# Folding a short convolution into TensorE products, a one-function softplus, and norms spread through DRAM

## The diff under test

- The convolution of chunks 2, 3 and 4 is computed from x on TensorE: the projection weights are turned, multiplied with diagonal matrices of the taps, and four products on shifted columns of x are added up in PSUM. Chunks 0, 1, 5, 6 and 7 keep the taps on VectorE, and chunk 5 has the three columns ahead of it projected by themselves.
- Softplus is one ScalarE function, written to the tile of the decay, instead of Abs, Exp, Ln and a VectorE operation.
- The sigmoids of the gates are 0.5 (1 + tanh(x/2)); the factors go into the weights and into D. Tanh is taken with the silu table or the sigmoid table, whichever is loaded.
- For the first 4, 6, 6 and 5 chunks of the four norms the variance is written as four strips of 128 columns, the inverse deviation is computed on 128 columns, stored to DRAM and read back to all partitions.
- The first part of x and the identity matrix change queues.
- The orders of all engines and of the PSUM banks are other ones (left out below).

```diff
+FOLDED = (2, 3, 4,)
+DIRECT = tuple(c for c in range(CHUNKS) if c not in FOLDED)
+SPREAD = (4, 6, 6, 5)
...
+        rstd_rows = [t[:, 0:P] for t in sq]
...
+        folded = decay[:, CHUNKS - 1].rearrange("p h (t n) -> p h t n", t=TAPS)
+        diagonals = decay[:, CHUNKS - 2].rearrange("p h (t n) -> p h t n", t=TAPS)
...
@@ sync
             sp.dma_start(w_in[:, 0:INNER], w_in_t[:, 0:INNER]).then_inc(small_in, 16)
+            sp.dma_start(whole[:, :, first], x_in[:, :, first]).then_inc(x_first, 16)
...
+            def keep_rstd(n):
+                def of(c):
+                    sp.wait_ge(rstd_done[n], c + 1)
+                    if c > 1:
+                        sp.wait_ge(norm_spread[n][c % 2], 16 * (c // 2))
+                    sp.dma_start(norm_rows_kept[n, c], rstd_rows[c][0:P:STRIP, :]).then_inc(norm_kept[n][c % 2], 16)
+                return of
+
+            def spread_rstd(n):
+                def of(c):
+                    sp.wait_ge(norm_kept[n][c % 2], 16 * (c // 2 + 1))
+                    sp.dma_start(rstd[c], norm_rows_kept[n, c].rearrange("s n -> (s n)").unsqueeze(0).broadcast_to([P, CHUNK])
+                                 ).then_inc(norm_spread[n][c % 2], 16)
+                return of
...
@@ tensor
+            def turn_rows(_):
...
+                    last = mm(out[:, h * P:(h + 1) * P], w_in[:, h * P:(h + 1) * P], ident)
...
+            def fold(_):
...
+                    mm(out, w_rows[:, h], diagonals[:, h].rearrange("p t n -> p (t n)")).then_inc(folds_ready, 1)
+
+            def convolve_x(c):
...
+                    out = in_chunk(take(("conv", c, h), xconv_done, 2 * c + h + 1))
+                    for shift in range(TAPS):
+                        skip_first = shift if c == 0 else 0
+                        last = mm(out[:, :, skip_first:], folded[:, h, HALO - shift],
+                                  whole[:, :, c * SPAN + skip_first - shift:(c + 1) * SPAN - shift],
+                                  shift == 0, shift == HALO, True)
+                    last.then_inc(conv_ready, 1)
...
@@ variance
-                    mm(take(("var", n, c), var_read[n], c + 1), mean_w[:, :], sq[c]).then_inc(var_ready[n], 1)
+                    out = take(("var", n, c), var_read[n], c + 1)
+                    if c < SPREAD[n]:
+                        for s in range(STRIPS):
+                            last = mm(out[strip(s), 0:P], mean_w[:, 0:STRIP], sq[c][:, s * P:(s + 1) * P], True, True, True)
+                    else:
+                        last = mm(out, mean_w[:, :], sq[c])
+                    last.then_inc(var_ready[n], 1)
...
@@ scalar
             def table(name):
+                if name == "tanh":
+                    name = loaded[0] if loaded[0] in ("silu", "sigmoid") else "sigmoid"
...
+                    elif name == "softplus":
+                        nc.scalar.preload_act_table(ACT.Softplus)
...
             def conv_silu(c):
...
+                    if c in FOLDED:
+                        act.wait_ge(conv_ready, 2 * FOLDED.index(c) + h + 1)
+                        nc.scalar.activation(xconv[:, c, h, :], psum_of("conv", c, h), ACT.Silu,
+                                             bias=vec[:, V_CONV_B + h:V_CONV_B + h + 1]).then_inc(xconv_done, 1)
...
-            def log_exp(c):
-                table("log")
...
+            def steps(c):
+                table("softplus")
                 for h in range(HALVES):
                     act.wait_ge(dt_ready, c * 2 + h + 1)
+                    nc.scalar.activation(decay[:, c, h, :], psum_of("dt", c, h), ACT.Softplus,
+                                         bias=vec[:, V_B_DT + h:V_B_DT + h + 1]).then_inc(dt_sum, 1)
...
             def inv_std ...
-                    nc.scalar.activation(rstd[c], psum_of("var", n, c), ACT.Ln, bias=eps[:, 0:1]).then_inc(var_read[n], 1)
+                    var = psum_of("var", n, c)
+                    out = rstd[c]
+                    if c < SPREAD[n]:
+                        var, out = var[:, 0:P], rstd_rows[c]
+                    nc.scalar.activation(out, var, ACT.Ln, bias=eps[:, 0:1]).then_inc(var_read[n], 1)
                     act.wait_ge(var_read[n], c + 1)
-                    nc.scalar.activation(rstd[c], rstd[c], ACT.Exp, scale=-0.5).then_inc(rstd_done[n], 1)
+                    nc.scalar.activation(out, out, ACT.Exp, scale=-0.5).then_inc(rstd_done[n], 1)
...
-                nc.scalar.activation(r[c], psum_of("fr", c), ACT.Sigmoid).then_inc(r_done, 1)
+                nc.scalar.activation(r[c], psum_of("fr", c), ACT.Tanh, scale=0.5).then_inc(r_done, 1)
...
@@ vector
+            tt(diagonals ..., ident ..., vec[:, V_CONV_W:...] ..., ALU.mult).then_inc(diagonals_made, 1)
...
+            def keep_folds(_):
+                for h in range(HALVES):
+                    dve.wait_ge(folds_ready, h + 1)
+                    nc.vector.tensor_copy(folded[:, h].rearrange("p t n -> p (t n)"), psum_of("fold", h)).then_inc(folds_made, 1)
...
-            def total(c):
...
-                    stt(out=decay[:, c, h, :], in0=psum_of("dt", c, h), scalar=minus_b_dt[:, h:h + 1], in1=state[:, c, h, :],
-                        op0=ALU.max, op1=ALU.add).then_inc(dt_sum, 1)
```

More of the change, by code:

```diff
@@ L182, in build @@
             [sem(f"{n}{m + 1}") for m in range(4)] for n in ("sq_done", "var_ready", "var_read", "rstd_done"))
+        norm_kept, norm_spread = (
+            [[sem(f"{n}{m + 1}_{odd}") for odd in range(2)] for m in range(4)] for n in ("norm_kept", "norm_spread"))
         ffn_ready, y2_done, x2_done = sem("ffn_ready"), sem("y2_done"), sem("x2_done")
@@ L203, in pipeline @@
             turns = [(place, n, CHUNKS - len(places) + i) for n, (_, places) in enumerate(work)
-                     for i, place in enumerate(places)]
+                     for i, place in enumerate(places) if place is not None]
             for _, n, c in sorted(turns):
@@ L236, in spread_gates @@
                              ).then_inc(gates_spread[c], 16)
+            def keep_rstd(n):
[11 more added lines that the diff above has]
+                return of
+            keep_rstd1, keep_rstd2, keep_rstd3, keep_rstd4 = (keep_rstd(n) for n in range(4))
+            spread_rstd1, spread_rstd2, spread_rstd3, spread_rstd4 = (spread_rstd(n) for n in range(4))
             def store(c):
@@ L240, in store @@
                 sp.dma_start(out_t[:, bass.ts(c, CHUNK)], result[c]).then_inc(stored, 16)
-            pipeline((keep_gates, (0, 2, 4, 6, 7, 10, 12, 14)), (spread_gates, (1, 3, 5, 8, 9, 11, 13, 15)),
-                     (store, (16, 17, 18, 19, 20, 21, 22, 23)))
+            pipeline((keep_rstd1, (14, 17, 20, 21, None, None, None, None)),
+                     (spread_rstd1, (15, 19, 22, 23, None, None, None, None)),
+                     (keep_rstd2, (24, 26, 28, 30, 32, 34, None, None)),
+                     (spread_rstd2, (25, 27, 29, 31, 33, 35, None, None)),
+                     (keep_rstd3, (36, 38, 40, 42, 43, 46, None, None)),
+                     (spread_rstd3, (37, 39, 41, 44, 45, 48, None, None)),
+                     (keep_rstd4, (47, 51, 53, 54, 58, None, None, None)),
+                     (spread_rstd4, (49, 52, 55, 57, 61, None, None, None)),
+                     (keep_gates, (0, 2, 3, 6, 8, 10, 12, 16)), (spread_gates, (1, 4, 5, 7, 9, 11, 13, 18)),
+                     (store, (50, 56, 59, 60, 62, 63, 64, 65)))
             sp.wait_ge(stored, 16 * CHUNKS)
@@ L268, in take @@
                 return bank[at]
+            def turn_rows(_):
+                pe.wait_ge(small_in, 16)
+                pe.wait_ge(ident_in, 16)
+                out = take("rows", rows_made, 1)
+                for h in range(HALVES):
+                    last = mm(out[:, h * P:(h + 1) * P], w_in[:, h * P:(h + 1) * P], ident)
+                last.then_inc(rows_ready, 1)
+            def fold(_):
+                pe.wait_ge(rows_made, 1)
+                pe.wait_ge(diagonals_made, 1)
+                for h in range(HALVES):
+                    out = take(("fold", h), folds_made, h + 1)
+                    mm(out, w_rows[:, h], diagonals[:, h].rearrange("p t n -> p (t n)")).then_inc(folds_ready, 1)
+            def convolve_x(c):
+                at = FOLDED.index(c)
+                if c == 0:
+                    pe.wait_ge(x_first, 16)
+                if c > 1:
+                    pe.wait_ge(x_rest, 16)
+                for h in range(HALVES):
+                    if at == 0:
+                        pe.wait_ge(folds_made, h + 1)
+                    out = in_chunk(take(("conv", c, h), xconv_done, 2 * c + h + 1))
[5 more added lines that the diff above has]
+                    last.then_inc(conv_ready, 1)
             def project(c):
+                at = DIRECT.index(c)
                 if c == 0:
@@ L273, in project @@
                     pe.wait_ge(x_first, 16)
-                if c == 2:
+                if c > 1:
                     pe.wait_ge(x_rest, 16)
+                if c == AFTER_FOLDED:
```

(151 more changed lines are left out.)

99 lines of the change are left out of this document (28 added, 71 removed).

## The computation

```python
xz = einsum('blh,ih->bli', x, W_in); x_proj, z = split(xz, 2)        # 256 inner channels
x_conv = silu(causal_depthwise_conv(x_proj, conv_w) + conv_b)        # 4 taps
x_ssm = x_conv @ W_x.T                                               # Bm, Cm (16 each), dt_in (256)
dt = softplus(dt_in @ W_dt.T + b_dt)
alpha = sigmoid(dt * 0.1)
B_gate, C_gate = sigmoid(mean(Bm)), sigmoid(mean(Cm))
gated = (1 - alpha) * B_gate * x_conv
h = scan(h = clip(alpha, 0.01, 0.99) * h_before + gated)
out = ((h * C_gate + D * x_conv) * silu(z)) @ W_out.T
x = layernorm(x + out)
x = layernorm(x + fp8(x / input_scale) * input_scale @ (weight_fp8 * weight_scale).T + bias)
q, k, v = x @ Wq.T + bq, x @ Wk.T + bk, x @ Wv.T + bv
x = layernorm(x + softmax(-0.5 * max(|q - k|^2, 0)) @ v)
xr, xk = mu_r * x + (1 - mu_r) * x_prev, mu_k * x + (1 - mu_k) * x_prev
x = layernorm(x + sigmoid(xr @ W_r.T) * (relu(xk @ W_k.T)^2 @ W_v.T))
```

## The kernel as it stood

| | |
|---|---|
| time, median of 3 runs | 244.6 us (243.23 to 244.63) |
| profiled execution: its time, its span | 244.94 us, 243.1 us |
| mean granted TensorE clock of the span | 0.979 of full speed |
| busy: TensorE, VectorE, ScalarE | 200.8, 208.9, 212.5 us |
| ScalarE, softplus: Abs L500, Exp L504, Ln L507, 16 each | 10.1, 9.2, 9.2 us |
| ScalarE, projection copies: L479 and L480, 16 each | 9.8, 12.7 us |
| ScalarE, halo copies L474, 14 | 2.4 us |
| ScalarE, table loads, 25 of 1.283 us | 32.0 us |
| ScalarE, gate sigmoid of 128 columns L514, 8 | 2.1 us |
| VectorE, 128x1024 operation of two tensors (L689), one | 1.217 us |
| VectorE, copy of 128x256 out of PSUM (L627), one | 0.416 us |
| TensorE, one of two 512-column products back to back | 0.86 us |
| TensorE, variance products (512 columns), 64 records | 34.7 us |
| TensorE, gate means (128 columns, four 32-row strips), 128 records | 5.1 us |
| DMA: gates' spreads, 256 KB each, to landing | 3.2 and 3.8 us |
| chain that ended last, by engine | ScalarE 60%, VectorE 19%, TensorE 14% |

### Profiler output for the unedited kernel

One profiled execution on the slowest core, in us unless ns is written; L12 is line 12 of the kernel. 1 busy time (PEld: TensorE's weight loads), 2 busy tenths in 40 slices (PEclk: granted clock), 3 DMA queues, 4 the chain that ended last, 5 costly groups with the idle time before them and its releaser, 6 DMA issues.

```text
span 243.1 us, 3948 instructions
## 1 busy us (share of the span) xinstructions
PE 200.8 (83%) x1466; PEld 94.7 (39%) x1466; DVE 208.9 (86%) x361; ACT 212.5 (87%) x359; POOL 0.2 (0%) x4
## 2 busy tenths in 40 slices
PE   0999968599947696398498998999989988989991
PEld 0464422144322242143135475435354555545330
DVE  1399979989999999989989999999999497699653
ACT  2559999999999999998369896899999897998994
POOL 0000000000000000000000000000000000000000
PEclk9999999979999999979889999999999999999999
DMA  6910000320204202202000000000001101000004
GB/s 178 382 51 0 1 1 3 93 81 25 62 0 105 69 3 88 86 1 88 1 0 3 3 3 0 3 0 0 4 0 43 47 3 46 3 0 0 33 31 155
DMA packets 12866, 10.29 MB, mean 42 GB/s; under 512 B 864, under 2 KB 11552, under 8 KB 12848
## 3 DMA queue, kind: packets, MB, share of 16 engines
q1 hardware_dynamic: 11664, 9.51, 12.4%
q10 hardware_dynamic: 1184, 0.53, 0.8%
HBM read 7.91 MB, written 2.13 MB: 41 GB/s over the span
## 4 chain that ended last, share of the span: by engine, by line
ACT 60%; DVE 19%; PE 14%; issue 3%; DMA 2%; ACTq 0%; DVEq 0%
PE psum L251 14%; ACT L456 5%; ACT silu_z L538 4%; ACT silu_z L540 4%; ACT L458 4%; ACT state L500 4%; ACT silu_z L531 4%; ACT decay L523 4%; ACT xconv L494 4%; ACT state L504 3%; ACT state L507 3%; ACT state L480 3%; ACT silu_z L488 3%; ACT xp L479 2%; DMA xT<-x_t 2%
## 5 line engine op out<-in xcount | busy, mean ns | idle before, releaser
L251 PE MATMUL psum<-silu_z,mean_w 128*128 128x512 f32 x64 | 34.7, 633 | 8.7 <-ACT silu_z L531 8.7
L251 PE MATMUL psum<-xT,w_in 128*128 128x512 f32 x64 | 32.9, 650 | 9.9 <-DMA xT<-x_t 6.2
L670 DVE SCALAR_TENSOR_TENSOR state<-xp,vec,state 128x512 f32<-128x512 f32 x48 | 32.5, 744 | 5.1 <-ACT state L480 5.1
L251 PE MATMUL psum<-xconv,comb 128*128 128x512 f32 x64 | 30.8, 630 | 5.5 <-ACT xconv L494 4.5
L538 ACT ACTIVATE silu_z<-psum,eps 128x512 f32<-128x512 f32 x32 | 22.0, 687 | 7.2 <-PE psum L251 7.0
L251 PEld LDWEIGHTS psum<-xT,w_in 128*128 128x128 f32 x64 | 12.1, 204 | 26.5 <-issue 16.6
L251 PE MATMUL psum<-state,w 128*128 128x512 f32 x32 | 17.0, 657 | 6.5 <-DVE state L729 4.2
L251 PEld LDWEIGHTS psum<-xconv,comb 128*128 128x128 f32 x64 | 12.3, 199 | 23.0 <-issue 14.0
L540 ACT ACTIVATE silu_z<-silu_z 128x512 f32<-128x512 f32 x32 | 20.2, 630 | 1.0
L251 PEld LDWEIGHTS psum<-silu_z,mean_w 128*128 128x128 f32 x64 | 11.1, 193 | 22.6 <-ACT silu_z L531 16.7
L706 DVE TENSOR_TENSOR_SCAN state<-decay,state 128x1024 f32<-128x1024 f32 x8 | 18.3, 2292 | 0.3
(11 more groups left out here) (111 smaller groups left out, 397.2 us busy)
## 6 DMA issues: line engine op xcount, KB each, us to landing
b_gate<-gate_rows_kept SPq DMA_DIRECT2D x8, 256.0 KB, 3.2
c_gate<-gate_rows_kept SPq DMA_DIRECT2D x8, 256.0 KB, 3.8
out_t<-c_gate SPq DMA_DIRECT2D x8, 256.0 KB, 2.2
xT<-x_t SPq DMA_DIRECT2D x1, 1536.0 KB, 9.2
w<-weights SPq DMA_DIRECT2D x1, 576.0 KB, 9.6
xT<-x_t ACTq DMA_DIRECT2D x1, 512.0 KB, 5.3
w<-weights SPq DMA_DIRECT2D x1, 512.0 KB, 5.7
w_in<-w_in_t SPq DMA_DIRECT2D x2, 128.0 KB, 3.2
```

Of the source, the lines that this page charges most:

```text
L251: return nc.tensor.matmul(out, lhs_t, rhs, start=first, stop=last, skip_group_check=open_group)
L670: stt(out=part, in0=xp[:, c % 2, h, :, tap:tap + SPAN], scalar=vec[:, col:col + 1], in1=part, op0=ALU.mult, op1=ALU.add).then_inc(after, 1)
```

## Timing with the edit

Run time went down by 9.2%.

The kernel after takes 221.55 us (median of 4 runs, 220.19 to 223.28) against 244.62 us before: a ratio of 0.9077, 95% interval 0.9037 to 0.9116. The profiled execution took 222.41 us, with a span of 220.6 us and a mean granted TensorE clock of 0.990.

A forecast was written before the change was run, and what follows sets the result against it. VectorE was taken to bound the kernel: 189 us busy, plus 18 us of head and tail, plus 9 of the 16 us of waits between, gave 216 us, range 206 to 229 us.

The forecast's parts named there:

- VectorE would fall to 189 us: VectorE busy time: loses 12.2 us of taps and 11.2 us of softplus endings, gains about 3.7 us, net some 20 us.
- ScalarE would fall by 43 us to 170 us: ScalarE busy time: softplus 28.5 to 11 us, projection copies 8.4, halo copies 1.5 and norms 15 us less.
- A norm on 128 columns: ScalarE's logarithm and exponential for 21 of 32 norms: 1.32 us to about 0.6 us each, saving 15 us.
- Table loads would stay at about 25: ScalarE's table loads, counted as unchanged by the change, about 25.
- TensorE would stay near 200 us: TensorE busy time: 18 products of 0.86 us and 2.5 us of folding added, 14 us given back, much overlapped.
- A variance in strips: TensorE's 21 variances in four strips: about 0.2 instead of 0.86 us each, like the gate means, giving back 14 us.
- VectorE would set the end: Whole kernel: VectorE's 189 us of work plus its idle time sets the time, 216 us.
- 9 of its 16 us of waits left: VectorE's waits between head and tail, mostly for ScalarE: 9 of 16 us stay since ScalarE no longer holds it.
- head and tail: VectorE's idle time at the kernel's start and end, about 9.5 and 8.8 us before, put at 18 us after.
- The forecast's own sum with all waits left: Whole kernel: if all 16 us of VectorE's waits between head and tail stay, the time is 223 us.
- The way to the other side: 21 norms' transfers in SyncE's in-order queue each hold VectorE 1.5 us longer: 247 us; chance of slower 0.06.

The follow-up runs named there:

- second order: Kernel after with the convolution of chunks 2, 3 and 4 as VectorE taps again, taps of chunks 5 to 7 later in VectorE's order: 230.47 us, ratio 0.9453.

## Review

### Why the kernel became faster, and where the forecast was off

The main cause is work taken off ScalarE and VectorE in the first layer. Before, the chain of work that ended last was almost all ScalarE's from 17 to 106 us, with three softplus operations per half chunk, and VectorE was nearly as full. The window of the kernel before from 14 to 106 us (us, busy TensorE, weight loads, VectorE, ScalarE, GpSimd, clock, DMA share, GB/s):

```profile
14.00:106.00 92.00, 72.15 (x261) 29.87 (x262) 87.39 (x132) 89.04 (x156) 0.00 (x0) 0.97 0.15 41
```

With softplus as one function alone, put into the kernel before, the time fell by 12.8 us, to 232.19 us. The convolution of three chunks on TensorE takes a further stretch off VectorE: with it put back on VectorE the kernel after took 231.49 and 230.47 us in the two orders tried, 9 to 10 us more.

The first layer scans its eight chunks one behind the other, and the start of the fifth scan shows where the lead is made. The kernel before starts it at 100.0 us, the new softplus alone brings it to 89.4 us, the rest of the change without the convolution to 87.1 and 87.2 us, and the whole change to 79.1 us. So of the lead of 20.9 us 10.6 us belong to the softplus and some 8 us to the convolution; the 2.2 to 2.3 us between (new orders, tanh, loads, strips) were not told apart. In time that middle step is 0.7 to 1.7 us, from 232.19 to 231.49 and 230.47 us, which is not clear of the noise, and its orders were made for the convolution.

The strips, variances written as four strips of 128 columns with their norms spread through DRAM, add no lead but hold it. With the norms not spread, the fifth scan came at the same time (79.5 against 79.1 us), but the rest up to the last norm took 147.4 us instead of 138.8 us, and the kernel 231.21 us. The second part is fuller than before, as less of the other work is done by the fifth scan. Behind it TensorE has 123.4 us of work in the kernel before, 136.8 us without the strips and 128.8 us with them; ScalarE has 123.1, 132.1 and 119.2 us. So the three parts, 12.8, 9 to 10 and 9.7 us, do not add to 23.1 us: each was measured beside other parts, with other engines next in line. What the strips are worth without the convolution was not tried.

Point by point, the forecast was 216 us, with a range of 206 to 229 us:

- VectorE would fall to 189 us by 18 taps and 16 closing softplus operations less: right, 189.3 us.
- ScalarE would fall by 43 us to 170 us: 175.0 us. Added up by groups of lines it did fall by 43.3 us (231.4 to 188.1 us). But the page counts overlapping neighbours once, and by that count it fell by 37.5 us; the sum of the groups was taken off the wrong total. A norm on 128 columns was put at about 0.6 us for its two functions and measured 0.67 us.
- Table loads would stay at about 25: there are 25 before and after.
- TensorE would stay near 200 us: 203.0 us. A variance in strips was put at 0.2 us instead of 0.86 us, like the gate means. That misread the row of the gate means: its 128 records are 16 sets of the eight that a variance in strips has, and its 5.1 us make 0.32 us a set. The timeline after shows 0.35 us from a variance's start to the next product's, as at 182.96 us below, so that 21 of them give back 10.7 us by this step, and not 14 us. Without the strips TensorE was 8.1 us busier.
- **VectorE would set the end, with 9 of its 16 us of waits left between head and tail, since ScalarE no longer holds it: this step failed.** The waits stayed at 15.6 us. In the first stage TensorE set the pace, whose 200 us the forecast had set aside as overlapped: it never paused between 14 and 90 us, and its chain took 62% of the span. With twelve VectorE taps left out the time stayed at 221.45 us; with twelve TensorE products left out it fell to 219.19 us. Of VectorE's waits 9.2 us lie between 130 and 200 us, and in them ScalarE is the last to release it for 1.5 us only; the transfers of the norms (4.1 us) and TensorE (2.7 us) hold it instead.
- The figure of 216 us came as near as it did partly by luck. Against the 222.41 us of the profiled execution the forecast put the waits 6.6 us too low and left out the 1.8 us by which the time exceeds the span, but it put head and tail 2.3 us too high, at 18 us for 15.7 us. The forecast's own sum with all waits left, 223 us, was nearer. That 189.3 + 15.7 + 15.6 us give the span of 220.6 us holds for the busy and idle time of any engine, and does not make VectorE the one that sets the end.
- The way to the other side, 1.5 us of waiting for each of the 21 transfers of norms: the transfer back took 3.3 us, near the 3 us forecast, but VectorE waited 8.4 us for all of them, 0.4 us each. Without them the kernel was 9.7 us slower.

The waits of VectorE in the kernel after from 130 to 200 us (engine line, waited for, us, times, longest us) show what holds it there, and its timeline at the end shows the one long wait for a transfer (start us, us, engine, line, idle before and its releaser):

```profile
DVE xT L916 <- DMA silu_z<-norm_rows_kept: 2.6, 3, 0.9
DVE c_gate L881 <- DMA silu_z<-norm_rows_kept: 1.5, 2, 0.8
DVE exp_sum L898 <- ACT xconv L672: 1.5, 1, 1.5
DVE state L907 <- PE psum L293: 1.4, 1, 1.4
DVE xconv L886 <- PE psum L293: 1.3, 2, 1.1
```

```profile
215.42 2.48 DVE L949 TENSOR_TENSOR c_gate<-psum,silu_z 128x512 f32<-128x512 f32 x4 [3.76 <-DMA silu_z<-norm_rows_kept]
```

The first of these four norms, the last spread one, waits 3.76 us for its transfer, and the three whole ones stand behind it. The last whole one had its factor from ScalarE at 216.3 us and was done by VectorE at 217.9 us, so by an estimate from these rows the wait costs at most some 0.9 us at the end. Whether the last spread norm would do better unspread was not tried.

The Trainium skill, Perfetto Trace Analysis, Identifying the Most-Contended Engine, says that the busy share of products is a poor measure of how near TensorE is to its limit. No run here measures that limit. What they show is that the busiest engine by the page of the profile, TensorE with 92%, did set the pace of the first stage; that 10.3 us less of its work was worth only 2.4 us came from VectorE, which was next in line.

### What to carry to other kernels

When work is moved from one busy engine to another, compare the new totals stage by stage: here the receiver, 72 us busy of 92 us in the first stage before, was full there afterwards. Where another engine is nearly as full, as here 86.6 us of 91 us beside TensorE's 91.0 us, a cut pays only until that engine takes the chain, so parts measured one at a time do not add up. A lead made early is kept only if the later stages can take the work faster, so look at a place in the middle of the timeline (here the fifth scan) beside the end.

### What the runs showed of the hardware

Four column strips overlap. A variance of 512 columns steps TensorE on by 0.86 us; as four strips of 128 columns it steps by 0.35 us, 2.5 times less. Eight records of 128 columns that are not in strips, the next ones in the timeline, step by 1.00 us; their weights are 128 columns wide and those of the strips 32, so the two differ in that as well. The timeline of the kernel after (start us, us, engine, line, records):

```profile
182.96 0.42 PE L293 MATMUL psum<-silu_z,mean_w 128*32 128x128 f32 x8
183.31 1.16 PE L293 MATMUL psum<-state,xconv 128*128 128x128 f32 x8
184.31 1.02 PE L293 MATMUL psum<-xconv,w 128*128 128x512 f32 x2
...
197.73 1.02 PE L293 MATMUL psum<-silu_z,mean_w 128*128 128x512 f32 x2
198.59 1.02 PE L293 MATMUL psum<-state,const 128*128 128x512 f32 x2
```

The Trainium skill, TensorE: Matmul & The Clock Gate, Measured speedup vs the span model, gives a measured speedup of 2.38 times for three column tiles of 512 columns packed together. No run here packs three; four strips of 128 columns against one product of 512 columns gave 2.5 times.

TensorE's clock fell where it had stood idle. In the second order of the run with the convolution on VectorE, TensorE had no product for 10.76 us and was then granted 0.62 over the next 4.8 us; there two w_in products (four records) took 3.25 us, against 1.96 us for as many at 23.22 us, where the granted clock was 1.00, 2.4 GHz. A mean of 0.62 lies between the two levels, so the stretch ran for the greater part at the lower one, 1.2 GHz. Windows and timeline of that run:

```profile
41.00:51.60 10.60, 0.00 (x0) 0.00 (x0) 10.53 (x15) 9.19 (x16) 0.00 (x0) 0.69 0.02 7
51.60:56.40 4.80, 4.75 (x36) 2.15 (x36) 4.65 (x9) 3.40 (x7) 0.00 (x0) 0.62 0.08 23
```

```profile
51.65 1.08 PE L293 MATMUL psum<-xconv,gates 128*32 128x128 f32 x16 [10.76 <-ACT xconv L598]
52.66 3.25 PE L293 MATMUL psum<-xT,w_in 128*128 128x512 f32 x4
```

In the kernel after, where TensorE has no gap in that stage, its clock is 1.00. A long gap is not the only thing that goes before a fall: later in that kernel the granted clock was 0.54 from 120.3 to 124.0 us, behind 2.6 us in which TensorE had been busy for 1.25 us, with no gap over 1 us.

A switch of ScalarE's table showed no cost beside the load where the timeline shows one. Timeline of the kernel after:

```profile
183.95 0.63 ACT L682 ACTIVATE xconv<-decay 128x512 f32<-128x512 f32 x1
184.60 1.28 ACT L551 ACT_TABLE_LOAD   x1
185.90 0.37 ACT L639 ACTIVATE silu_z<-psum,eps 128x128 f32<-128x128 f32 x1
```

The load starts 0.02 us behind the operation ahead of it, and the next operation 0.02 us behind the load. The Trainium skill, ScalarE: Activation LUTs, What ACT_TABLE_LOAD costs, gives about 1,283 ns for the load, which agrees with 1.28 us, and some 1,380 ns of draining for each switch, which this trace does not show: here a switch costs about 1.3 us.
